# A graph network of four layers: expert rows turned a tile ahead, gate logits beside the norm, sums begun with the nodes

**Trace summary.** The page is one execution under the profiler, slowest core; times in us unless marked ns, Lnnn a source line. Parts: engine busy times, 40 slices in busy tenths (PEclk is TensorE's granted clock), DMA queues, the critical chain, the costliest instruction groups (busy, mean ns, idle before and its releaser), DMA issues. The chain is left out here.

```text
span 7956.0 us, 71703 instructions
## 1 busy us (share of the span) xinstructions
PE 5666.7 (71%) x20790; PEld 3431.2 (43%) x20790; DVE 4328.9 (54%) x10694; ACT 1000.9 (13%) x2613; POOL 4151.7 (52%) x4069
## 2 busy tenths in 40 slices
PE   4764757746677778858594777377778888884886
PEld 3543434325544333346443444254443224333775
DVE  7565367773255545552346877676644884556111
ACT  1211011111110010022100222111010001001221
POOL 1876737724457747705272766007743774771232
PEclk9996578858888876669755999689889997655998
DMA  1110423325533423326432334103334773333454
GB/s 50 41 42 20 95 86 102 104 50 159 149 98 105 98 76 105 104 60 182 108 77 47 98 94 97 35 29 102 103 77 134 209 209 94 105 105 88 154 162 125
DMA packets 355847, 791.04 MB, mean 99 GB/s; under 512 B 96685, under 2 KB 212666, under 8 KB 341298
## 3 DMA queue, kind: packets, MB, share of 16 engines
q0 software_dynamic: 213504, 491.66, 24.9%
q1 hardware_dynamic: 141963, 294.80, 10.9%
HBM read 708.94 MB, written 77.24 MB: 99 GB/s over the span
## 5 line engine op out<-in xcount | busy, mean ns | idle before, releaser
L2052 PE MATMUL bank<-arena 128*125 128x256 f32 (+3 forms) x5824 | 2579.6, 544 | 892.5 <-DMA arena<-TAB,arena 405.9
L2035 POOL DMA_INDIRECT arena<-TAB,arena x2080 | 1983.0, 953 | 1377.7 <-DMA TAB<-arena 740.1
L2052 PEld LDWEIGHTS bank<-arena 128*125 128x125 f32 x5824 | 1116.4, 231 | 2305.6 <-DVE arena L2075 721.8
L2095 DVE TENSOR_TENSOR arena<-bank,arena 125x256 f32 (+3 forms) x2912 | 1359.1, 467 | 1265.2 <-PE bank L2052 984.9
L2035 POOL DMA_INDIRECT arena<-TABa,arena x832 | 838.1, 1007 | 570.7 <-DVEq L138 254.2
L2075 DVE TENSOR_SCALAR arena<-arena 128x125 f32<-128x125 f32 x2080 | 669.2, 322 | 68.3 <-DMA TAB<-arena 36.1
L1263 POOL DMA_INDIRECT SUM<-arena x192 | 307.9, 1604 | 623.5 <-DVE arena L1484 588.8
L1672 POOL DMA_INDIRECT REC<-arena x400 | 469.6, 1174 | 290.5 <-DVE arena L1890 168.8
L1314 PE MATMUL bank<-arena 128*128 128x256 f32 x2048 | 487.3, 394 | 136.5 <-DVE arena L1472 69.5
L1481 DVE TENSOR_TENSOR arena<-bank,arena 128x512 f32<-128x512 f32 x96 | 66.4, 692 | 926.9 <-PE bank L1328 926.9
L297 PE MATMUL bank<-arena 128*125 128x256 f32 (+4 forms) x1600 | 444.4, 425 | 96.3 <-DVE arena L2188 31.8
(11 more groups left out here) (498 smaller groups left out, 5709.2 us busy)
## 6 DMA issues: line engine op xcount, KB each, us to landing
arena<-L_ffn_pack SPq DMA_DIRECT2D x32, 2054.0 KB, 8.4
arena<-L_ffn_pack SPq DMA_DIRECT2D x64, 1026.0 KB, 5.4
arena<-TAB,arena POOLq DMA_INDIRECT x2080, 2.8
arena<-DLR SPq DMA_DIRECT2D x52, 500.0 KB
arena<-SLR SPq DMA_DIRECT2D x31, 500.0 KB
arena<-TABa,arena POOLq DMA_INDIRECT x832, 2.8
TAB<-arena SPq DMA_DIRECT2D x20, 625.0 KB
arena<-L_ffn_b SPq DMA_DIRECT2D x96, 128.0 KB, 5.4
```

The lines of the kernel that those rows point to most:

```text
L2035: e.indirect_dma_start(out=m.G[k % RING][:, 0:m.width], out_offset=None, in_=m.table[:, :], in_offset=bass.IndirectOffsetOnAxis(ap=eidx[:, ...
L2052: e.matmul(ps[0:P, 0:m.full], m.S[k % SRING], m.G[k % RING], start=True, stop=True).then_inc(*put("pass_p", m.g, "summed", k))
L2095: e.tensor_tensor(o, banks.of(m.g, "added", k)[0:P, 0:m.full], o, ALU.add).then_inc(*put("pass_v", m.g, "added", k))
```

**Old kernel.**

| what | value |
|---|---|
| time, median of 3 (lowest to highest) | 7951.56 us (7947.24 to 7951.78) |
| the profiled execution's own time | 7957.73 us |
| its span | 7956.0 us |
| TensorE (PE) matmuls busy | 5666.7 us, 71% |
| VectorE (DVE) busy | 4328.9 us, 54% |
| GpSimd (POOL) busy | 4151.7 us, 52% |
| ScalarE (ACT) busy | 1000.9 us, 13% |
| mean granted TensorE clock | 0.797 of full speed |

**Computes.**

```python
xn = _layernorm(x)
x = x + gnn(xn, edges) + mix(xn)          # sums over edges: segment_sum(msg[src], dst)
xf = _layernorm(x)
logits = xf @ gate_w + gate_b             # [3125, 8]
w, idx = top_k(weights_of(logits), 2)     # softmax, or shares of the two best
h = act(xf @ W1[e] + b1[e])               # 256 -> 512 (layers 0, 1) or 1024 (layer 3)
y = h @ W2[e] + b2[e]
x = x + sum over the two experts of w * y
```

**Patch.** The gathered rows of tile k+1 are turned after the hidden layer of tile k, ahead of the output of k-1, and VectorE copies them before the results of k-1; there are four buffers of gathered rows, and GpSimd fetches three tiles ahead. The gates' logits are computed chunk by chunk within the turning of the norm before, and the gates' weights are loaded a stage earlier. SUM starts as a copy of X and not of zeros, and is loaded back into X without an add; in the last layer it is copied from DRAM to DRAM as the result. A chain of 24 additions becomes 8 scans. In the edge passes a sum waits for the sum before it, and no longer for VectorE's latest instruction.

```diff
-    def turn_pe(e, g, src, ready):
+    def turn_pe(e, g, src, ready, gate=None):
+
         for c, (n0, w) in enumerate(CH):
             for kk in range(2):
-                ps, before = banks.take(g, "turned", c, kk)
+                ps, before = banks.take(g, "turned", c, kk, hi=7 if gate else 8)
                 if before:
                     e.wait_ge(*of(*before))
                 for i in range(w // P):
@@ -261,6 +262,10 @@
                         e.wait_ge(*of(*ready(t)))
                     ins = e.transpose(ps[:, i * P:(i + 1) * P], src[:, t, kk * 128:(kk + 1) * 128], ident[0:P, 0:P])
                 ins.then_inc(*put("turn_p", g, "turn", c, kk))
+            if gate and c:
+                gate(c - 1)
+        if gate:
+            gate(len(CH) - 1)
...
-    def norm_pe(e, g):
-        turn_pe(e, g, XN, lambda t: (g, "tile", t))
+    gateW, gateb = at(PV + 496, 2, 8, p=128), [at(PV + 512 + 8 * i, 8) for i in range(2)]
+
+    def norm_pe(e, g, m=None):
+
+        def gate(c):
+            n0, w = CH[c]
+            if c == 0:
+                e.wait_ge(*of(m.g, "loads"))
+            for k in range(2):
+                e.wait_ge(*of(g, "turned", c, k))
+            for t in range(n0 // P, (n0 + w) // P):
+                for k in range(2):
+                    ins = e.matmul(ps[0:P, t * 8:t * 8 + 8], XT[:, k, t * P:(t + 1) * P], gateW[:, k, :], start=(k == 0),
+                                   stop=(k == 1))
+            ins.then_inc(*put("moe_p", m.g, "logitsmm"))
+
+        if m:
+            ps, before = banks.take(m.g, "logits", lo=7, hi=8)
+            if before:
+                e.wait_ge(*of(*before))
+        turn_pe(e, g, XN, lambda t: (g, "tile", t), gate if m else None)
...
-            self.XR = [at(o + i * 512, 2, D, p=128) for i in range(3)]
-            o += 1536
+            self.XR = [at(o + i * 512, 2, D, p=128) for i in range(4)]
...
+    def gate_sp(e, m):
+        e.dma_start(gateW, mat(inp[m.gate_w])).then_inc(*land("moe_w", m.g, "gate"))
+        for v, name in zip(m.gb, m.biases):
+            e.dma_start(v, vec_n(name)).then_inc(*land("moe_w", m.g, "loads"))
...
+        def begin():
+
+            for t0 in range(0, T, 5):
+                e.dma_start(rows(SUM[0:N, :], P)[:, t0:t0 + 5, :], X[:, t0:t0 + 5, :]).then_inc(*land("moe_z", g, "empty"))
+
+        if m.affine:
+            begin()
         for t0 in range(0, T, 5):
             if m.affine:
                 for t in range(t0, t0 + 5):
                     e.wait_ge(*of(g, "tile", t))
             e.dma_start(rows(XNT[0:N, :], P)[:, t0:t0 + 5, :], XN[:, t0:t0 + 5, :]).then_inc(*land("moe_t", g, "table"))
-        e.dma_start(SUM[0:N, :].rearrange("(p a) (c d) -> p (a c) d", p=P, d=128), bcast(zeros[0:P, :], 2 * T)).then_inc(*land("moe_z", g, "empty"))
+        if not m.affine:
+            begin()
...
-            e.dma_start(m.back[:, t0:t0 + 5, :], rows(SUM[0:N, :], P)[:, t0:t0 + 5, :]).then_inc(
-                *land("moe_b%d" % i, g, "back", i))
+            if m.last:
+                part = slice(t0 * P, (t0 + 5) * P)
+                e.dma_start(out[part, :].rearrange("(p a) f -> p (a f)", a=5),
+                            SUM[part, :].rearrange("(p a) f -> p (a f)", a=5)).then_inc(*land("out"))
+            else:
+                e.dma_start(X[:, t0:t0 + 5, :], rows(SUM[0:N, :], P)[:, t0:t0 + 5, :]).then_inc(
+                    *land("moe_b%d" % i, g, "back", i))
+                for t in range(t0, t0 + 5):
+                    book.steps[g, "x", "done", t] = book.steps[g, "back", i]
...
-                i = k % 3
-                if k > 2:
-                    e.wait_ge(*of(g, "xmm", k - 3))
+                i = k % 4
+                if k > 3:
+                    e.wait_ge(*of(g, "xmm", k - 4))
...
-        fetch(0)
-        fetch(1)
+        for k in range(3):
+            fetch(k)
         e.wait_ge(*of(g, "empty"))
         for k in range(NT):
-            fetch(k + 2)
+            fetch(k + 3)
...
-        ps, before = banks.take(g, "logits")
-        if before:
-            e.wait_ge(*of(*before))
-        e.wait_ge(*of(g, "loads"))
-        for t in range(T):
-            for k in range(2):
-                ins = e.matmul(ps[0:P, t * 8:t * 8 + 8], XT[:, k, t * P:(t + 1) * P], m.Wg[:, k, :], start=(k == 0),
-                               stop=(k == 1))
-        ins.then_inc(*put("moe_p", g, "logitsmm"))
...
-        def hidden(k):
-            i, j3 = k % 2, k % 3
+        def turned(k):
             ps, before = banks.take(g, "xe", k)
             if before:
                 e.wait_ge(*of(*before))
@@ -1300,8 +1330,11 @@
             for kk in range(2):
                 for j in range(2):
                     ins = e.transpose(ps[:, kk * SLOTS + j * 128:kk * SLOTS + (j + 1) * 128],
-                                      m.XR[j3][:, j, kk * 128:(kk + 1) * 128], ident[:, :])
+                                      m.XR[k % 4][:, j, kk * 128:(kk + 1) * 128], ident[:, :])
             ins.then_inc(*put("moe_p", g, "xmm", k))
+
+        def hidden(k):
+            i, j3 = k % 2, k % 3
...
+        turned(0)
         for k in range(NT + 1):
             if k < NT:
                 hidden(k)
+            if k + 1 < NT:
+                turned(k + 1)
             if k:
                 outputs(k - 1)
...
-        for t in range(1, T):
-            settle(e, e.tensor_tensor(m.OF[:, t, :], m.OF[:, t - 1, :], m.TO[:, t - 1, :], ALU.add), "moe_v")
+        for x in range(8):
+            ins = e.tensor_tensor_scan(m.OF[:, 1:T, x], ones[0:P, 1:T], m.TO[:, 0:T - 1, x], 0.0, ALU.mult, ALU.add)
+        settle(e, ins, "moe_v")
...
+        entries(0)
         for k in range(NT + 1):
-            if k < NT:
-                entries(k)
+            if k + 1 < NT:
+                entries(k + 1)
             if k:
                 results(k - 1)
-        for i, t0 in enumerate(range(0, T, 5)):
-            e.wait_ge(*of(g, "back", i))
-            xv = X[:, t0:t0 + 5, :]
-            e.tensor_tensor(xv, xv, m.back[:, t0:t0 + 5, :], ALU.add).then_inc(*put("moe_v", g, "added", i))
-        for t in range(T):
-            book.steps[g, "x", "done", t] = book.steps[g, "added", t // 5]
...
-            e.wait_ge(*last("pass_v"))
+            if k:
+                e.wait_ge(*of(m.g, "added", k - 1))
...
-        norm_pe(e, "n0f")
+        norm_pe(e, "n0f", moes[0])
...
+        gate_sp(e, moes[0])
...
-        for t0 in range(0, T, 5):
-            e.wait_ge(*of("f3", "x", "done", t0 + 4))
-            e.dma_start(rows(out, P)[:, t0:t0 + 5, :], X[:, t0:t0 + 5, :]).then_inc(*land("out"))
```

More of the change, by code:

```diff
@@ L1157, in program, with __init__ @@
     class Moe:
-        def __init__(self, g, pre, hid, fn, kind, gate_w, biases, affine=False):
+        def __init__(self, g, pre, hid, fn, kind, gate_w, biases, affine=False, last=False):
             self.g, self.pre, self.hid, self.fn, self.kind = g, pre, hid, fn, kind
-            self.gate_w, self.biases, self.affine = gate_w, biases, affine
+            self.gate_w, self.biases, self.affine, self.last = gate_w, biases, affine, last
             self.hp = hp = hid // 128
@@ L1168, in __init__ @@
             s = o + 400
-            self.Wg = at(s, 2, 8, p=128)
-            self.gb = [at(s + 16 + 8 * i, 8) for i in range(len(biases))]
+            self.gb = gateb[0:len(biases)]
             s += 64
@@ L1193, in __init__ @@
             o += 3 * wc
-            self.XR = [at(o + i * 512, 2, D, p=128) for i in range(3)]
-            o += 1536
+            self.XR = [at(o + i * 512, 2, D, p=128) for i in range(4)]
+            o += 2048
             self.XE = [at(o + i * 512, 2, SLOTS, p=128) for i in range(2)]
@@ L1202, in __init__ @@
             assert o <= Q0, o
-            self.back = at(XN0, T, D)
+    def gate_sp(e, m):
+        e.dma_start(gateW, mat(inp[m.gate_w])).then_inc(*land("moe_w", m.g, "gate"))
+        for v, name in zip(m.gb, m.biases):
+            e.dma_start(v, vec_n(name)).then_inc(*land("moe_w", m.g, "loads"))
     def moe_sp(e, m):
         g = m.g
-        e.dma_start(m.Wg, mat(inp[m.gate_w])).then_inc(*land("moe_w", g, "gate"))
-        for v, name in zip(m.gb, m.biases):
-            e.dma_start(v, vec_n(name)).then_inc(*land("moe_w", g, "loads"))
+        def begin():
[3 more added lines that the diff above has]
+            begin()
         for t0 in range(0, T, 5):
@@ L2896, in program @@
             Moe("f1", "L1_ffn", 512, ACT.Relu, "two", "L1_ffn_Wg", ["L1_ffn_bg", "L1_ffn_bias"]),
-            Moe("f3", "L3_ffn", 1024, ACT.Gelu, "share", "L3_ffn_Wr", ["L3_ffn_br"], affine=True)]
+            Moe("f3", "L3_ffn", 1024, ACT.Gelu, "share", "L3_ffn_Wr", ["L3_ffn_br"], affine=True, last=True)]
     def fence(e, k):
@@ L2935, in tensor_program @@
         l1_gnn_pe(e)
-        norm_pe(e, "n1f")
+        norm_pe(e, "n1f", moes[1])
         r = rest(e, r + 1)
@@ L2961, in tensor_program @@
         l3_gnn_pe(e)
-        norm_pe(e, "n3f")
+        norm_pe(e, "n3f", moes[2])
```

(2 more changed lines are left out.)

**Forecast.** TensorE was taken to set the pace in the three expert stages, GpSimd in the edge passes. Savings of 155 + 30 + 49 + 15 = 249 us gave 7702 us, range 7655 to 7765 us.

**Effect.** The edit saved 3.1% of the run time.

The changed kernel takes 7702.74 us (median of 8 runs, 7684.19 to 7711.43) against 7951.67 us before (8 runs): a ratio of 0.9687, 95% interval 0.9676 to 0.9697, or 249 us less. The profiled execution has a span of 7706.3 us (7956.0 before) and a mean granted TensorE clock of 0.799 (0.797).

What follows compares the result with a forecast made beforehand.

Steps and rivals of the forecast that it cites:

- The experts' loop: Three expert stages: closing TensorE's gaps saves 1.35 us a tile in the first two (84 us), 71 us in the last: 155 us.
- the forecast 2.3 us a tile: Last expert stage (layer 3): rows turned and copied a tile ahead save 2.3 us a tile, 31 x 2.3 = 71 us.
- The gates beside the norm: Each expert stage: the gates' logits only fill the norm's TensorE gaps, 7 us; with the scan 3 x 10 = 30 us saved.
- the stores of the table: Expert stages: the later stores of the table and of the nodes may eat some of the gates' 30 us; no size given.
- The scan: Each expert stage: the scan saves an estimated 3 us more, within the 10 us a stage of the gates' term.
- The ends of the stages: Stage ends: sums landing in X let the norm run beside loads, 12 us twice; the kernel's end 25 us; together 49 us.
- The norm beside the loads: Stage ends: with the sums landing in X the next norm runs beside the loads, saving 12 us, twice.
- The very end: End of the kernel: the store of the result (26.17 us of issues) falls away for one copy in memory, 25 us saved.
- The edge passes: Edge passes: GpSimd sets the pace; VectorE's shorter wait saves, as a guess, 15 us in the two passes with attention.
- The strongest way to a slower end: Expert stages: denser experts lower TensorE's clock or wait for weights, 3 us a tile, 288 us lost, about 8145 us; slower: 0.02.

**Why the prediction was right in its total, and where it was wrong.**

The forecast was 7702 us and 249 us less; measured were 7702.74 us and 249 us less. That they agree so closely is chance: of its four terms one held as a sum, one had the wrong sign and two were too small.

- **The experts' loop, forecast 155 us, measured 155.4 us between the traces.** This is the main cause of the outcome: with the loop's change alone in the kernel before, the time fell from 7963.48 to 7807.34 us (ratio 0.9801, 0.9785 to 0.9817), 156 of the 249 us. TensorE set the pace of the 96 tiles and stood idle in each until the turned rows were copied; with the next tile's rows turned and copied in time, those gaps closed. The mechanism was right, but both parts were mis-sized, in opposite ways. Layer 3 brought 86.2 us and not 71: the forecast 2.3 us a tile is what the shorter tiles gained (16.53 to 14.30 us), but ten of 31 had taken 18.2 us, and their further 17 us in all, of the lower clock, were not in the sum. TensorE at full occupation (457 of 459 us) also kept its full clock, 1.00 instead of 0.96. Layers 0 and 1 brought 69 us and not 84: a quiet tile gained more than forecast (9.30 to 7.37 us, 1.93 us and not 1.35: the idle was 1.5 us a tile, and groups of matmuls without a wait between them overlap by 0.16 us at each change), but single late gathers stopped TensorE, and after a stop of 4.38 us the output behind it took 5.89 instead of 3.63 us. With one more tile of fetch these two loops took 239.5 and 240.3 us instead of 258.7 and 263.0 us.
- **Why the loop needed both of its halves.** I treated the deeper fetch as a detail. By itself it brought nothing (ratio 1.0002), because VectorE copied the turned rows only behind the results of the tile before. The early turning by itself cost 484 us (8447.49 us), because a gather was then issued behind the sums of a tile and wanted at once: TensorE waited 181.5 us for gathers in layer 0's 32 tiles.
- **The gates beside the norm, forecast -30 us, measured +15.8 us.** This step failed. I took it that the gate matmuls would fill TensorE's gaps in the norm. They can't start in them: they need turned rows in SBUF, and VectorE and ScalarE copy only after their last norm tile, so the first gate matmul came 11.3 us after the first transpose, and two thirds of the norm's transposes then stood behind gates. The logits came 0.5 us sooner. And I had counted the stores of the table as something that "may eat some of it", where they ate all: in layers 0 and 1 they had run beside the 21.14 us of gate matmuls; now they began after the gates, and VectorE waited 6.35 us for them in layer 0 and 8.30 us in layer 1 (nothing before), and 17.27 us in layer 3 (4.95 us before). With the gates put back behind the norm the three heads (from the norm's first transpose to the experts' first tile) fell by 42 us, and the kernel took 7673.68 us, a ratio of 0.9647 against 0.9687. The scan did what was forecast: 4.81 us of additions became 0.99 us.
- **The ends of the stages, forecast -49 us, measured -67.1 us.** The norm beside the loads brought 11.5 and 12.4 us, forecast 12 each. The very end was the mis-sized term: 43.2 us and not 25. I priced the copy from DRAM to DRAM like the loads that it replaces (18 us of issues, and then the landing); its five issues took 3.17 us and all was there after 12.4 us. No run undid the ends alone.
- **The edge passes, forecast -15 us, measured about -42 us.** The wait was guessed to be worth 15 us. None of the five passes without attention became faster. In the two with attention I took GpSimd for the bound, too, with a little wait here and there. In layer 2's VectorE was the bound: it waited 90 us in all for its own last instruction, 388 times, while GpSimd waited 127.5 us for TensorE, and the pass fell from 605.1 to 562.5 us. With that wait put back the pass took 605.3 us again. Against it stands the first pass of layer 3, 9.5 us longer without the wait.

The strongest way to a slower end, denser experts that lower the clock or wait for weights (put at 8145 us), did not come about in layer 3 (clock 1.00, no wait for weights shown). In layers 0 and 1 a mild form of it did: granted clock 0.97 where it was 1.00 and 0.99, from waits for rows (11.7 and 16.4 us) and hardly for weights (0.2 us).

**What to carry to other kernels.**

When work is moved a step ahead, count the step for everything that feeds it: here the order of the engines and the depth of the fetch were worth 156 us together and nothing, or much less than nothing, apart. Before moving work beside other work, look at what ran beside it so far: moving the gates left the stores exposed. And a total that comes out right proves no term; only stretches read one by one, and runs that undo one part, do.

**What the runs showed of the hardware that was not expected.**

- A wait of VectorE for its own last instruction has a price. With the wait the sum started 0.63 us after the start of the instruction before it (0.42 us long, and then 0.21 us idle); without it after 0.35 us, so that the two overlap in the trace; over all such pairs of layer 2's pass the medians are 0.64 and 0.34 us. The Trainium skill's page "VectorE: DVE Perf Modes" (The DRAIN you can't avoid) reports that eight copies took the same time with a semaphore after each as with one after the last, and that the semaphore cost nothing extra there. For this pair of instructions the runs differ: putting the wait back cost about 43 us of the kernel, so the measurement decides here.
- A copy of 3.2 MB from DRAM to DRAM in five parts, issued in 3.17 us, was done within 12.4 us; in the same trace the five stores of as much from SBUF took 17.67 us to issue, and 26.35 us behind others.
- TensorE pays twice for a stop: 4.4 to 6.3 us idle for a gather, and up to 2.3 us more in the 16 instructions of the output behind it (5.89 and 5.95 us instead of 3.63 us). The granted clock over these two outputs was 0.61 and 0.60, against 1.00 over a quiet one: of its two levels, 1.2 and 2.4 GHz, mostly the lower.
- The first pass of layer 3 takes 542.8 to 543.7 us in the three kernels without the edge wait and 532.1 to 535.1 us in the five with it. In it TensorE waits 34.9 us for VectorE's sums without the wait (21.0 us before, 23.1 us with the wait put back). Why a removed wait lengthens this pass was not tried and stays open.
